# Three edits to the order of a round: the copy and the root of the newest pair go later, and one projection goes behind a transpose

## The chip, the core and the metric

The kernel runs on one core of one Trainium2 chip. A core has TensorE (PE) for matmuls, which write to PSUM; VectorE (DVE), ScalarE (ACT) and GpSimd (POOL) for everything else; and SyncE (SP), which here only issues DMA. Each engine runs its own list of instructions in order and waits at semaphores for the others. The metric is the device time of one execution in microseconds (us).

## The reference

The input is 32 sequences of 750 tokens with 256 channels, f32. Three parts follow one another:

```
h = low_pass(low_pass(x))            # two strided 8-tap filters: 750 -> 378 -> 192 tokens
h = h + attn(layernorm(h))           # RWKV
h = h + moe(layernorm(h))            # 8 experts, top 2

attn: k = x Wk^T, r = x Wr^T, v = r
      y = wkv scan over the tokens (running maximum, two decayed sums)
      out = (sigmoid(r) * y) Wo^T
moe:  logits = x Wr + b; two best experts, softmax over the two
      out = sum of gate * (relu(x W1 + b1) W2 + b2)
```

## The kernel before

The program has two stages. `tokens_to_experts` (lines 139 to 881) does the filters, the attention, both norms and the router, and writes token rows and lists of tokens for each expert. `experts` then gathers tiles and runs the feed-forward nets. Everything below is about the first stage.

It handles two sequences (a pair, 384 tokens) at a time, 16 pairs in all. The work is a pipeline of five steps, written by hand in each engine's function `body(p0, p1, p2, p3, p4)`. In a round p0 is the newest pair and p4 the oldest, four pairs behind; `rounds` calls the body 20 times, with missing pairs in the first and last four. Each engine runs its body's instructions in the order in which they are written; nothing reorders them.

- p0: PE filters the pair (conv_ps, L471, L477); ACT copies it to h (L390); DVE takes statistics (st, L581, mv, L586); ACT makes the reciprocal root rs from them (`root`, L363: lv, then rs); DVE makes nb from mv and rs (`shift`, L589).
- p1: ACT normalises h to xn (L375). PE transposes xn to kr_ps (L459), ACT copies it to xnT (L396). PE makes four projections kr(0) to kr(3) of it (L494): two halves of k into kpad, two of v, each copied out by ACT (`kr`, L361). They share two PSUM banks, so kr(2) waits for the copy of kr(0), kr(3) for that of kr(1).
- p2: the scan over the tokens. DVE: running maximum pp (L614), differences dl (L619). ACT: exponentials ey, es, er (L382, L399, L400) and clamps dist. DVE: t, e2sv, sums sbb and sa, denominators div, numerator num (L638 to L680). ACT: lnd and inv (L428, L431), the reciprocal of div.
- p3: DVE multiplies num and inv to oT (L629). PE projects it to wo_ps (L486, `project`). DVE adds h, giving h1 (L647; rows call the tile h), and takes its statistics; ACT makes the root, DVE shifts, ACT writes xs (L417); PE transposes xs to tp_ps and wo_ps; ACT copies to x2T (L425); PE makes the router's logits in cnt_ps (L529).
- p4: DVE chooses two experts in 25 small router steps. `route_to(k)` runs steps up to number k, `route_on` one more; they are laid between the larger instructions. Step 16 is `gate_sum` (ed1, L767), which needs ACT's exponential ed (L403). Step 17 is `places`, which needs PE's ranks. POOL then writes the lists by indirect DMA.

The wait ahead of the projection on PE is for oT; the one ahead of h1 on DVE is for wo_ps.

Of the kernel before, what the change touches and what calls it, by code (L numbers as in the profile page):

```python
# [23 lines left out]
ACT = mybir.ActivationFunctionType  # L24
# [114 lines left out]
def tokens_to_experts(nc, x, taps, taps_down, wkT, wrT, woT, decay, first, rw, rb, out, rows, lists, tables):  # L139
# [12 lines left out]
    with ctx:  # L152
# [95 lines left out]
        def tile_of_h(q, t):  # L248
            return h[:, bass.ds(q.at(3, t), 1), :].rearrange("p a c -> p (a c)")
# [98 lines left out]
        def _(act):  # L348
# [6 lines left out]
            def body(p0, p1, p2, p3, p4):  # L355
# [21 lines left out]
                if p2:  # L377
# [5 lines left out]
                    for n, (sign, bias) in enumerate(((1.0, nw), (-1.0, w))):  # L383
                        for k in range(HC):
                            a = slice(2 * k, 2 * k + 2)
                            act.activation(dist[:, n, a, :], dl[:, a, :], ACT.Relu, bias=bias[:, k:k + 1], scale=sign).then_inc(clamped, 1)
                if p0:
                    act.wait_ge(conv_done, p0.at(1, 1))
                    act.sem_inc(act_seen, 1)
                    act.activation(h[:, bass.ds(p0.at(3), 3), :], conv_ps[:, 0:3 * C].rearrange("p (t c) -> p t c", c=C),  # L390
                                   ACT.Copy).then_inc(h_taken, 1)
                if p1:
                    act.wait_ge(kr_done, p1.at(4))
                    for k in range(HC):
# [2 lines left out]
                if p2:  # L397
                    act.wait_ge(clamped, p2.at(4, 4))
                    act.activation(es[:, :, :, 1:TP], dist[:, :, :, :], ACT.Exp, scale=-1.0).then_inc(exps, 1)  # L399
                    act.activation(er[:, :, :], v[:, p2.s, :, 1:TP], ACT.Exp, scale=-1.0).then_inc(er_ready, 1)  # L400
                if p4:
                    act.wait_ge(route, p4.at(N_ROUTE, 14))
                    act.activation(ed[:, :], dm[:, :], ACT.Exp).then_inc(gate_exp, 1)  # L403
                if p1:
                    kr(0)
                    kr(1)
                if p0:
                    root(p0, ln1, N_LN1, 6, mv1[:, :, 1], lv1, rs1, rstd1)
                if p3:
                    root(p3, ln2, N_LN2, 7, mv2[:, :, 1], lv2, rs2, rstd2)  # L410
                if p1:
# [14 lines left out]
                if p2:  # L426
                    act.wait_ge(state, p2.at(N_STATE, 5))
                    act.activation(lnd[:, :, :], div[:, :, :], ACT.Ln).then_inc(inv_ready, 1)  # L428
                    act.wait_ge(inv_ready, p2.at(2, 1))
                    act.wait_ge(o_ready, p2.at(N_OUT))  # L430
                    act.activation(inv[:, :, :], lnd[:, :, :], ACT.Exp, scale=-1.0).then_inc(inv_ready, 1)  # L431
# [4 lines left out]
        def _(pe):  # L436
# [61 lines left out]
            def body(p0, p1, p2, p3, p4):  # L498
                if p0:
                    conv_first(p0)  # L500
                    conv_rest(p0)
                if p1:
                    if p1.first():
                        pe.wait_ge(loaded, 16 * 5)
                    pe.wait_ge(xn_ready, p1.at(3, 3))
                    pe.wait_ge(kr_taken, p1.at(4))
                    for k in range(HC):
                        transposes(xn, kr_ps[k], t1_done, k, True)
                if p3:
                    project(p3)  # L510
                if p4:
                    ranks(p4)
                if p1:
                    pe.wait_ge(t1_taken, p1.at(HC, HC))
                    for j in range(4):
                        kr(p1, j)
                if p3:
                    pe.wait_ge(xn2_ready, p3.at(3, 3))
                    pe.wait_ge(ln2, p3.at(N_LN2, 1))
                    pe.wait_ge(t2T_taken, p3.at(HC))  # L520
                    for k in range(HC):
                        transposes(xs[:, p3.s], x2_ps[k], t2T_done, k, False)
                if p3:
                    pe.wait_ge(t2T_taken, p3.at(HC, HC))
                    if not p3.first():
                        pe.wait_ge(route, p3.at(N_ROUTE, 19 - N_ROUTE))
                    for t in range(3):
                        for k in range(HC):
                            last = pe.matmul(cnt_ps[:, t * E:(t + 1) * E], x2T[:, k, t * P:(t + 1) * P], rws[:, k, :],  # L529
                                             start=k == 0, stop=k == HC - 1)  # L530
                    last.then_inc(lg_done, 1)
# [15 lines left out]
        def _(dve):  # L547
# [29 lines left out]
            def statistics(q, src, st, mv, done, n, at, step):  # L577
                dve.wait_ge(done, q.at(n, at))
                dve.sem_inc(stats_seen, 1)
                for t in range(3):  # L580
                    dve.bn_stats(st[:, t, :], src(t)).then_inc(done, 1)  # L581
                    step()
                for t in range(3):
                    dve.wait_ge(done, q.at(n, at + t + 1))
                    dve.sem_inc(stats_seen, 1)
                    dve.bn_aggr(mv[:, t, :], st[:, t, :]).then_inc(done, 1)  # L586
                    step()

            def shift(q, mv, rs, nb, roots, used, done):  # L589
                dve.wait_ge(roots, q.at(2, 2))  # L590
# [6 lines left out]
            def body(p0, p1, p2, p3, p4):  # L597
# [35 lines left out]
                if p2:  # L633
# [3 lines left out]
                    dve.wait_ge(state, p2.at(N_STATE))  # L637
                    dve.scalar_tensor_tensor(out=t2[:, :, :], in0=ey[:, :, :], scalar=CAP, in1=v[:, p2.s, :, 1:TP],  # L638
                                             op0=ALU.min, op1=ALU.mult).then_inc(state, 1)
                if p0:  # L640
                    dve.wait_ge(h_taken, p0.at(1, 1))
                    statistics(p0, lambda t: tile_of_h(p0, t), st1, mv1, ln1, N_LN1, 0, lambda: route_to(min(14, routed[0] + 2)))
                route_to(14)
                if p3:
                    dve.wait_ge(wo_done, p3.at(1, 1))
                    dve.wait_ge(h1_stored[p3.s], p3.slot_at(48))
                    dve.tensor_tensor(h1[:, p3.s], wo_ps[:, 0:3 * C].rearrange("p (t c) -> p t c", c=C),  # L647
                                      h[:, bass.ds(p3.at(3), 3), :], ALU.add).then_inc(ln2, 1)
                    route_to(15)
                    statistics(p3, lambda t: h1[:, p3.s, t, :], st2, mv2, ln2, N_LN2, 1, lambda: route_to(16))  # L650
                if p2:
                    dve.wait_ge(exps, p2.at(N_EXP, 3))
                    dve.wait_ge(seeded, p2.at(2, 2))
# [1 line left out]
                                      ALU.mult).then_inc(state, 1)  # L655
                if p3:
                    shift(p3, mv2, rs2, nb2, rstd2, xn2_ready, ln2)
                if p0:
                    shift(p0, mv1, rs1, nb1, rstd1, xn_ready, ln1)
                route_to(19)  # L660
                if p2:

# [7 lines left out]
                    route_to(22)  # L670
                    dve.wait_ge(er_ready, p2.at(1, 1))
                    dve.tensor_scalar(div[:, 1, :], er[:, :, :].rearrange("p a t -> p (a t)"), EMAX, 1.0, ALU.min, ALU.add).then_inc(state, 1)
                if p2:
                    dve.wait_ge(state, p2.at(N_STATE, 2))
                    dve.tensor_tensor_scan(flat(sa), e1s.rearrange("p a t -> p (a t)"), flat(e2sv), 0.0, ALU.mult, ALU.add).then_inc(state, 1)
                route_to(N_ROUTE)
                if p2:
                    dve.wait_ge(state, p2.at(N_STATE, 6))
                    dve.wait_ge(o_ready, p2.at(N_OUT))
                    dve.tensor_tensor(num[:, :].rearrange("p (a t) -> p a t", t=T), t2[:, :, :], sa[:, :, 0:T], ALU.add).then_inc(state, 1)  # L680
# [612 lines left out]
```

## Time and profile before

| | |
|---|---|
| median of 3 runs | 1094.29 us (1094.21 to 1095.18) |
| profiled execution | 1094.29 us, span 1092.1 us, granted TensorE clock 0.931 |
| busy in the span | PE 932.0, DVE 824.2, ACT 620.2, POOL 511.5 us |
| first stage | about the first 393 us |

The page shows the span in 40 slices, one digit each for tenths busy:

```profile
PE   6787878778855407999999999999999999999994
DVE  2689989989997636777778778778678678778762
ACT  2777777787775304555556555556555555456451
PEclk9889898999887557999999999999999999999998
```

The first 13 or so slices are the first stage: DVE fills them most. PEclk is the clock that TensorE was granted, in tenths of 2.4 GHz.

### The profile page before, as it was taken

The page shows a single profiled execution, that of the slowest core. Times are in us where ns is not written, and L with a number is a line of the kernel's source. Part 1 is how long each engine was busy: PE and PEld are TensorE (multiplying, and loading weights), DVE is VectorE, ACT ScalarE, POOL GpSimd, SP SyncE. Part 2 cuts the span into 40 slices and gives each one's busy share as a digit, 9 for nine tenths or more (in the row PEclk, how much of TensorE's full clock was granted, in tenths as well). Part 3 has the DMA queues.
Part 4 walks back from the last instruction along what each step waited for, and adds up shares of the span by engine and source line. Part 5 has one row for each costly group of instructions (what it writes and reads, how often), then busy time and mean ns, then how long its engine had stood idle before and what let it go on. Part 6 is the DMA issues. An engine that isn't in the chain of part 4 may idle for free. (4 is left out here: it accounts for less than half of the span.)

```text
span 1092.1 us, 19101 instructions
## 1 busy us (share of the span) xinstructions
PE 932.0 (85%) x5742; PEld 782.8 (72%) x5742; DVE 824.2 (75%) x2076; ACT 620.2 (57%) x1150; POOL 511.5 (47%) x462
## 2 busy tenths in 40 slices
PE   6787878778855407999999999999999999999994
PEld 4455555555544406998998998998998899899893
DVE  2689989989997636777778778778678678778762
ACT  2777777787775304555556555556555555456451
POOL 0003432342343434557457557457457557557424
PEclk9889898999887557999999999999999999999998
DMA  9223443443311326446556556556555556556413
GB/s 290 82 87 102 125 108 101 129 116 101 101 30 41 46 54 242 122 126 204 131 124 185 151 120 163 174 120 154 177 127 145 161 152 145 145 168 144 131 26 38
DMA packets 72695, 138.98 MB, mean 127 GB/s; under 512 B 11949, under 2 KB 63790, under 8 KB 68682
## 3 DMA queue, kind: packets, MB, share of 16 engines
q0 software_dynamic: 31136, 98.34, 34.0%
q1 hardware_dynamic: 41514, 40.08, 13.2%
q8 instruction: 23, 0.38, 0.1%
q14 instruction: 22, 0.18, 0.1%
HBM read 110.52 MB, written 27.86 MB: 127 GB/s over the span
## 5 line engine op out<-in xcount | busy, mean ns | idle before, releaser
L1089 ACT ACTIVATE hid<-hp,b 128x512 f32<-128x512 f32 (+1 forms) x248 | 158.8, 640 | 302.3 <-PE hp L1124 295.9
L1136 PE MATMUL acc<-whi,hhi 128*128 128x256 f32 x880 | 245.8, 279 | 0.0
L1136 PE MATMUL acc<-whi,hlo 128*128 128x256 f32 x880 | 245.8, 279 | 0.0
L1136 PE MATMUL acc<-wlo,hhi 128*128 128x256 f32 x880 | 245.3, 279 | 0.0
L1220 DVE CAST hhi<-hid 128x512 fp32r<-128x512 f32 (+1 forms) x248 | 107.1, 432 | 148.0 <-ACT hid L1089 147.2
L1051 POOL DMA_INDIRECT out_rows<-yout,dest x110 | 180.0, 1637 | 63.8 <-issue 51.6
L1124 PE MATMUL hp<-xhi,whi 128*128 128x512 f32 (+1 forms) x496 | 187.8, 379 | 10.0 <-DVE xlo L1167 7.7
L1124 PE MATMUL hp<-xlo,whi 128*128 128x512 f32 (+1 forms) x496 | 183.8, 371 | 0.0
L1124 PE MATMUL hp<-xhi,wlo 128*128 128x512 f32 (+1 forms) x496 | 183.6, 370 | 0.0
L1065 ACT ACTIVATE whi<-raw 128x512 fp32r<-128x512 f32 x248 | 154.7, 626 | 32.5 <-DMA raw<-in_ew,idx 32.5
L1136 PEld LDWEIGHTS acc<-wlo,hhi 128*128 128x128 f32 x880 | 165.3, 188 | 9.0
L1136 PEld LDWEIGHTS acc<-whi,hhi 128*128 128x128 f32 x880 | 165.1, 188 | 8.4
L1163 DVE TENSOR_TENSOR wlo<-raw,whi 128x512 fp32r<-128x512 f32 x248 | 169.4, 685 | 1.0 <-ACT whi L1065 1.0
L1136 PEld LDWEIGHTS acc<-whi,hlo 128*128 128x128 f32 x880 | 165.3, 188 | 0.0
L1222 DVE TENSOR_TENSOR hlo<-hid,hhi 128x512 fp32r<-128x512 f32 (+1 forms) x248 | 158.0, 637 | 8.5
L341 POOL DMA_INDIRECT expert_lists<-tid,slots x96 | 107.1, 1116 | 98.9 <-DVE slots L796 74.6
L1006 POOL DMA_INDIRECT xg<-token_rows,tid x110 | 112.2, 1020 | 54.8 <-issue 42.2
L1124 PEld LDWEIGHTS hp<-xhi,whi 128*128 128x128 f32 x496 | 93.7, 189 | 21.0 <-DVE wlo L1163 6.9
L1124 PEld LDWEIGHTS hp<-xlo,whi 128*128 128x128 f32 x496 | 93.5, 189 | 18.1
L1124 PEld LDWEIGHTS hp<-xhi,wlo 128*128 128x128 f32 x496 | 93.8, 189 | 8.7
L996 POOL DMA_INDIRECT raw<-in_ew,idx x31 | 32.4, 1045 | 127.3 <-issue 77.0
L486 PE MATMUL wo_ps<-wo,oT 128*128 128x256 f32 x192 | 55.3, 448 | 27.1 <-DVE oT L629 27.1
(187 smaller groups left out, 1449.9 us busy)
## 6 DMA issues: line engine op xcount, KB each, us to landing
xin<-in_x SPq DMA_DIRECT2D x32, 512.0 KB, 5.6
xin<-in_x SPq DMA_DIRECT2D x32, 256.0 KB, 5.8
token_rows<-xs SPq DMA_DIRECT2D x16, 259.0 KB, 2.6
out_rows<-h SPq DMA_DIRECT2D x16, 256.0 KB, 3.6
token_rows<-xs SPq DMA_DIRECT2D x32, 64.8 KB, 2.4
out_rows<-h SPq DMA_DIRECT2D x32, 64.0 KB, 3.7
xg<-token_rows,tid POOLq DMA_INDIRECT x110, 2.9
out_rows<-yout,dest POOLq DMA_INDIRECT x110, 4.0
```

What stands on the lines that cost most here:

```text
L341: pool.indirect_dma_start(lists, bass.IndirectOffsetOnAxis(slots[:, p4.s, c:c + 1], 0), tid[:, p4.s, c % 3:c % 3 + 1], None).then_inc(list ...
L486: last = pe.matmul(wo_ps[:, t * C:(t + 1) * C], oT[:, k, t * P:(t + 1) * P], wo[:, k, :], start=k == 0, stop=k == HC - 1)
L996: pool.indirect_dma_start(raw[:, j.s, :], None, ew, bass.IndirectOffsetOnAxis(idx[:, j.i, 0:1], 0)).then_inc(w_in[j.s], 16)
L1006: pool.indirect_dma_start(xg[:, j.s, r, :], None, rows, bass.IndirectOffsetOnAxis(tid[:, j.s, r:r + 1], 0)).then_inc(x_in[j.s], 16)
L1051: pool.indirect_dma_start(out[:, :], bass.IndirectOffsetOnAxis(dest[:, j.i, r:r + 1], 0), yout[:, j.s, r, :], None, compute_op=ALU.add).th ...
L1065: act.activation(whi[:, j.s, k * PIECE:(k + 1) * PIECE], raw[:, j.s, k * PIECE:(k + 1) * PIECE], ACT.Copy).then_inc(whi_done, 1)
L1089: act.activation(hid[:, c % 2, 0:j.r * P], hp[c % 2][:, 0:j.r * P], ACT.Relu, bias=b1[:, j.s, c:c + 1]).then_inc(hid_done, 1)
L1124: last = pe.matmul(hp[c % 2][:, 0:j.r * P], w_[:, j.s, at:at + P], x_[:, j.s, k, 0:j.r * P], start=n == 0, stop=n == 3 * HC - 1)
L1136: last = pe.matmul(acc_of(j, r), h_[:, c % 4, r * P:(r + 1) * P], w_[:, j.s, at:at + C], start=c == 0 and n == 0 and r % 2 == 0, stop=c == ...
L1163: dve.tensor_tensor(wlo[:, j.s, a], raw[:, j.s, a], whi[:, j.s, a].bitcast(F32), ALU.subtract).then_inc(wlo_done, 1)
L1220: dve.tensor_copy(hhi[:, c % 4, 0:j.r * P], hid[:, c % 2, 0:j.r * P]).then_inc(hhi_done, 1)
L1222: dve.tensor_tensor(hlo[:, c % 4, 0:j.r * P], hid[:, c % 2, 0:j.r * P], hhi[:, c % 4, 0:j.r * P].bitcast(F32), ALU.subtract).then_inc(hlo_ ...
```

## The change

Nothing is added to or taken from what is computed. Three groups of work move within the body, on ACT, PE and DVE.

1. ACT: the copy of h for p0 goes from ahead of xnT to between the copies of kr(0) and kr(1). ed for p4 goes from ahead of kr(0) to behind kr(1). The root of p0 goes from ahead of p3's root to between lnd and inv, at the end of the round.
2. PE: kr(3) goes from behind kr(2) to behind the transposes of xs, ahead of the logits.
3. DVE: the statistics of p0 go from ahead of h1 to ahead of the scan sa, and `shift` of p0 goes behind sa. Router steps are laid anew between: steps 5 to 13 follow t at once; 15, 16 and 17 stand within p3's statistics, and the last three within p0's.

```diff
@@ ACT @@
-                if p0:
-                    act.wait_ge(conv_done, p0.at(1, 1))
-                    act.sem_inc(act_seen, 1)
-                    act.activation(h[...], conv_ps[...], ACT.Copy).then_inc(h_taken, 1)
                 if p1:
                     ... (xnT)
                     act.activation(er[:, :, :], v[:, p2.s, :, 1:TP], ACT.Exp, scale=-1.0).then_inc(er_ready, 1)
+                if p1:
+                    kr(0)
+                if p0:
+                    act.wait_ge(conv_done, p0.at(1, 1))
+                    act.sem_inc(act_seen, 1)
+                    act.activation(h[...], conv_ps[...], ACT.Copy).then_inc(h_taken, 1)
+                if p1:
+                    kr(1)
                 if p4:
                     act.wait_ge(route, p4.at(N_ROUTE, 14))
                     act.activation(ed[:, :], dm[:, :], ACT.Exp).then_inc(gate_exp, 1)
-                if p1:
-                    kr(0)
-                    kr(1)
-                if p0:
-                    root(p0, ln1, N_LN1, 6, mv1[:, :, 1], lv1, rs1, rstd1)
                 if p3:
                     root(p3, ln2, N_LN2, 7, mv2[:, :, 1], lv2, rs2, rstd2)
...
                     act.activation(lnd[:, :, :], div[:, :, :], ACT.Ln).then_inc(inv_ready, 1)
+                if p0:
+                    root(p0, ln1, N_LN1, 6, mv1[:, :, 1], lv1, rs1, rstd1)
@@ PE @@
-                    for j in range(4):
+                    for j in range(3):
                         kr(p1, j)
...
                         transposes(xs[:, p3.s], x2_ps[k], t2T_done, k, False)
+                if p1:
+                    kr(p1, 3)
@@ DVE @@
                     dve.bn_aggr(mv[:, t, :], st[:, t, :]).then_inc(done, 1)
-                    step()
...
-                if p0:
-                    dve.wait_ge(h_taken, p0.at(1, 1))
-                    statistics(p0, ..., lambda: route_to(min(14, routed[0] + 2)))
                 route_to(14)
...
-                    route_to(15)
-                    statistics(p3, ..., lambda: route_to(16))
+                    route_on()
+                    statistics(p3, ..., route_on)
...
-                if p0:
-                    shift(p0, mv1, rs1, nb1, rstd1, xn_ready, ln1)
                 route_to(19)
...
                     dve.tensor_scalar(div[:, 1, :], ...)
+                if p0:
+                    dve.wait_ge(h_taken, p0.at(1, 1))
+                    statistics(p0, ..., route_on)
                 if p2:
                     ... (sa)
                 route_to(N_ROUTE)
+                if p0:
+                    shift(p0, mv1, rs1, nb1, rstd1, xn_ready, ln1)
```

DVE around h1, before, from the router step dm to the router step place. In these rows h is h1, ed is ed1, and st, mv and nb are those of p3, except for the first BN_AGGR and the second nb, which are p0's:

```order
L753 TENSOR_TENSOR dm<-m 128x3
L586 BN_AGGR mv<-st 128x2
L647 TENSOR_TENSOR h<-wo_ps,h 128x768
L757 TENSOR_SCALAR xs<-i 128x3
L581 BN_STATS st<-h 128x6
L762 CAST tid<-tok 128x3
L581 BN_STATS st<-h 128x6 x2
L586 BN_AGGR mv<-st 128x2 x3
L654 TENSOR_TENSOR e2sv<-es,v 128x772
L592 SCALAR_TENSOR_TENSOR nb<-mv,rs 128x3 x2
L767 TENSOR_SCALAR ed<-ed 128x3
L771 TENSOR_TENSOR place<-cnt_ps,region_ends 128x24
```

The same stretch after the change:

```order
L756 TENSOR_TENSOR dm<-m 128x3
L647 TENSOR_TENSOR h<-wo_ps,h 128x768
L760 TENSOR_SCALAR xs<-i 128x3
L585 BN_STATS st<-h 128x6
L765 CAST tid<-tok 128x3
L585 BN_STATS st<-h 128x6
L770 TENSOR_SCALAR ed<-ed 128x3
L585 BN_STATS st<-h 128x6
L774 TENSOR_TENSOR place<-cnt_ps,region_ends 128x24
L590 BN_AGGR mv<-st 128x2 x3
L654 TENSOR_TENSOR e2sv<-es,v 128x772
L595 SCALAR_TENSOR_TENSOR nb<-mv,rs 128x3
```

The router's ed and place have moved from behind nb into p3's statistics; p0's aggregate and nb have left the stretch.

ACT, the later part of a round before, from ed on. The first lv and rs are p0's, the second p3's:

```order
L403 ACTIVATE ed<-dm 128x3
L361 ACTIVATE kpad<-kr_ps 128x2x192 x2
L366 ACTIVATE lv<-mv,c_eps 128x3
L368 ACTIVATE rs<-lv 128x3
L366 ACTIVATE lv<-mv,c_eps 128x3
L368 ACTIVATE rs<-lv 128x3
L361 ACTIVATE v<-kr_ps 128x2x192
L417 ACTIVATE xs<-h,nb,rs 128x256 x3
L361 ACTIVATE v<-kr_ps 128x2x192
L425 ACTIVATE x2T<-tp_ps 128x384
L425 ACTIVATE x2T<-wo_ps 128x384
L428 ACTIVATE lnd<-div 128x1536
```

After the change, from ed on; kpad, h and kpad stand ahead of it. The first lv and rs are p3's, the second p0's:

```order
L407 ACTIVATE ed<-dm 128x3
L366 ACTIVATE lv<-mv,c_eps 128x3
L368 ACTIVATE rs<-lv 128x3
L361 ACTIVATE v<-kr_ps 128x2x192
L416 ACTIVATE xs<-h,nb,rs 128x256 x3
L361 ACTIVATE v<-kr_ps 128x2x192
L424 ACTIVATE x2T<-tp_ps 128x384
L424 ACTIVATE x2T<-wo_ps 128x384
L427 ACTIVATE lnd<-div 128x1536
L366 ACTIVATE lv<-mv,c_eps 128x3
L368 ACTIVATE rs<-lv 128x3
L433 ACTIVATE inv<-lnd 128x1536
```

ed now follows both kpad copies, and p0's root follows lnd.

PE from kr(0) to the logits, before:

```order
L494 MATMUL kr_ps<-xnT,wk 128x384 x4
L494 MATMUL kr_ps<-xnT,wr 128x384 x4
L459 MATMUL tp_ps<-ident,xs 128x128 x3
L459 MATMUL wo_ps<-ident,xs 128x128 x3
L529 MATMUL cnt_ps<-rws,x2T 128x8 x6
```

After the change:

```order
L496 MATMUL kr_ps<-xnT,wk 128x384 x4
L496 MATMUL kr_ps<-xnT,wr 128x384 x2
L461 MATMUL tp_ps<-ident,xs 128x128 x3
L461 MATMUL wo_ps<-ident,xs 128x128 x3
L496 MATMUL kr_ps<-xnT,wr 128x384 x2
L533 MATMUL cnt_ps<-rws,x2T 128x8 x6
```

The last two matmuls with wr are kr(3); they now stand behind the transposes of xs.

## Rows read from the trace of the kernel before

**Rows 1.** Stretches: us, then busy us (xinstructions) by engine, granted clock, DMA.

```profile
194.00:215.12 21.12, 15.24 (x86) 10.27 (x85) 19.23 (x54) 16.26 (x31) 7.54 (x9) 0.99 0.41 112
```

**Rows 2.** Timeline of DVE in one round: start us, us, engine line op.

```profile
199.26 0.94 DVE L638 SCALAR_TENSOR_TENSOR t<-ey,v 128x768 f32<-128x768 f32 x1
...
201.11 0.43 DVE L581 BATCH_NORM_STATS2 st<-h 128x6 f32 x1 [0.91 <-ACT h L390]
...
204.32 0.96 DVE L647 TENSOR_TENSOR h<-wo_ps,h 128x768 f32<-128x768 f32 x1
...
205.43 0.43 DVE L581 BATCH_NORM_STATS2 st<-h 128x6 f32<-128x256 f32 x1
...
206.91 0.96 DVE L654 TENSOR_TENSOR e2sv<-es,v 128x772 f32<-128x772 f32 x1
...
208.91 1.76 DVE L663 TENSOR_TENSOR_SCAN sbb<-es 128x772 f32<-128x772 f32 x1
...
212.22 1.76 DVE L675 TENSOR_TENSOR_SCAN sa<-es,e2sv 128x772 f32<-128x772 f32 x1
...
214.25 0.96 DVE L680 TENSOR_TENSOR num<-t,sa 128x768 f32<-128x768 f32 x1
...
215.12 1.76 DVE L614 TENSOR_TENSOR_SCAN pp<-wseq,kpad 128x772 f32<-128x772 f32 x1
```

**Rows 3.** Timeline of PE in the same round.

```profile
199.38 2.85 PE L486 MATMUL wo_ps<-wo,oT 128*128 128x256 f32 x12 [2.63 <-DVE oT L629]
...
204.00 2.82 PE L494 MATMUL kr_ps<-xnT,wk 128*128 128x384 f32 x8
...
210.32 0.54 PE L459 MATMUL tp_ps<-ident,xs 128*128 128x128 f32 x3 [0.93 <-ACT xs L417]
...
210.70 0.49 PE L459 MATMUL wo_ps<-ident,xs 128*128 128x128 f32 x3
...
211.96 1.50 PE L529 MATMUL cnt_ps<-rws,x2T 128*128 128x8 f32 x12 [0.77 <-ACT x2T L425]
```

**Rows 4.** Timeline of ACT in the same round.

```profile
199.96 0.79 ACT L390 ACTIVATE h<-conv_ps 128x768 f32 x1
...
205.56 0.49 ACT L361 ACTIVATE kpad<-kr_ps 128x384 f32<-128x384 f32 x1 [1.34 <-PE kr_ps L494]
...
206.85 0.49 ACT L361 ACTIVATE kpad<-kr_ps 128x384 f32<-128x384 f32 x1 [0.80 <-PE kr_ps L494]
...
207.67 0.28 ACT L366 ACTIVATE lv<-mv,c_eps 128x3 f32<-128x3 f32 x1
...
208.53 1.57 ACT L417 ACTIVATE xs<-h,nb,rs 128x256 f32<-128x256 f32 x3
...
211.35 0.48 ACT L425 ACTIVATE x2T<-wo_ps 128x384 f32<-128x384 f32 x1
...
212.33 1.48 ACT L428 ACTIVATE lnd<-div 128x1536 f32<-128x1536 f32 x1 [0.49 <-DVE div L672]
```

**Rows 5.** Timeline of DVE in the first round without p0.

```profile
326.95 0.17 DVE L720 TENSOR_TENSOR oh<-cand,i 128x24 f32<-128x24 f32 x1
...
328.55 0.15 DVE L753 TENSOR_TENSOR dm<-m 128x3 f32<-128x3 f32 x1
...
331.26 0.96 DVE L647 TENSOR_TENSOR h<-wo_ps,h 128x768 f32<-128x768 f32 x1 [2.56 <-PE wo_ps L486]
```

**Rows 6.** Stretches around two projections.

```profile
47.20:52.66 5.46, 0.87 (x6) 0.64 (x6) 5.29 (x7) 4.45 (x8) 0.00 (x0) 0.83 0.00 2
...
52.66:57.60 4.94, 4.94 (x12) 3.95 (x13) 2.22 (x7) 4.81 (x8) 0.00 (x0) 0.50 0.00 0
...
199.38:202.23 2.85, 2.85 (x12) 2.19 (x12) 1.91 (x6) 2.85 (x6) 2.55 (x2) 1.00 0.45 134
```

**Rows 7.** Timeline of ACT and DVE in the first rounds.

```profile
29.86 0.49 ACT L361 ACTIVATE v<-kr_ps 128x384 f32<-128x384 f32 x1 [0.80 <-PE kr_ps L494]
...
41.88 0.16 DVE L592 SCALAR_TENSOR_TENSOR nb<-mv,rs 128x3 f32<-128x3 f32 x1 [3.20 <-ACT rs L368]
```

More of the change, by code:

```diff
@@ L386, in body @@
                             act.activation(dist[:, n, a, :], dl[:, a, :], ACT.Relu, bias=bias[:, k:k + 1], scale=sign).then_inc(clamped, 1)
-                if p0:
-                    act.wait_ge(conv_done, p0.at(1, 1))
-                    act.sem_inc(act_seen, 1)
-                    act.activation(h[:, bass.ds(p0.at(3), 3), :], conv_ps[:, 0:3 * C].rearrange("p (t c) -> p t c", c=C),
-                                   ACT.Copy).then_inc(h_taken, 1)
                 if p1:
@@ L400, in body @@
                     act.activation(er[:, :, :], v[:, p2.s, :, 1:TP], ACT.Exp, scale=-1.0).then_inc(er_ready, 1)
+                if p1:
[3 more added lines that the diff above has]
+                    act.sem_inc(act_seen, 1)
+                    act.activation(h[:, bass.ds(p0.at(3), 3), :], conv_ps[:, 0:3 * C].rearrange("p (t c) -> p t c", c=C),
+                                   ACT.Copy).then_inc(h_taken, 1)
+                if p1:
+                    kr(1)
                 if p4:
@@ L428, in body @@
                     act.activation(lnd[:, :, :], div[:, :, :], ACT.Ln).then_inc(inv_ready, 1)
+                if p0:
+                    root(p0, ln1, N_LN1, 6, mv1[:, :, 1], lv1, rs1, rstd1)
+                if p2:
                     act.wait_ge(inv_ready, p2.at(2, 1))
@@ L639, in body @@
                                              op0=ALU.min, op1=ALU.mult).then_inc(state, 1)
-                if p0:
-                    dve.wait_ge(h_taken, p0.at(1, 1))
-                    statistics(p0, lambda t: tile_of_h(p0, t), st1, mv1, ln1, N_LN1, 0, lambda: route_to(min(14, routed[0] + 2)))
                 route_to(14)
@@ L648, in body @@
                                       h[:, bass.ds(p3.at(3), 3), :], ALU.add).then_inc(ln2, 1)
-                    route_to(15)
-                    statistics(p3, lambda t: h1[:, p3.s, t, :], st2, mv2, ln2, N_LN2, 1, lambda: route_to(16))
+                    route_on()
+                    statistics(p3, lambda t: h1[:, p3.s, t, :], st2, mv2, ln2, N_LN2, 1, route_on)
                 if p2:
@@ L672, in body @@
                     dve.tensor_scalar(div[:, 1, :], er[:, :, :].rearrange("p a t -> p (a t)"), EMAX, 1.0, ALU.min, ALU.add).then_inc(state, 1)
+                if p0:
+                    dve.wait_ge(h_taken, p0.at(1, 1))
+                    statistics(p0, lambda t: tile_of_h(p0, t), st1, mv1, ln1, N_LN1, 0, route_on)
                 if p2:
```

## The prediction

> **What bounds the kernel now.** I read the page's slices first: VectorE (DVE), ScalarE (ACT) and TensorE (PE) are all half used in the first third, and the change touches only that third. There the work goes in rounds: five pairs of sequences in flight, each in another stage, so a round ends when every engine has done its share. I then read one steady round by stretches, from one scan of pp to the next. From 194.00 to 215.12 DVE is busy 19.23 us, ACT 16.26, PE 15.24 of 21.12 [rows 1]: DVE sets the round. I take this round for all twelve that have five live pairs.
>
> The timeline of DVE shows what it loses. It waits 0.91 us for the copy of h before the first statistics, and a little for the rs of both norms, inside the 2.00 us between e2sv and sbb that hold 1.3 us of work [rows 2]. Everything else is back to back. Below I count from the round's start: R+x is 194.00+x.
>
> PE and ACT have slack, and it is not spread evenly. PE's projection wo_ps waits for oT (its row shows 2.63 us of gap) and runs to R+8.23 [rows 3]. h1 needs it only at R+10.32 [rows 2], 2.1 us later. That 2.1 us, which the statistics of p0 now fill, is the hidden cover that matters here.
>
> **The change part by part.** No arithmetic is added or dropped. DVE loses the 0.91 us wait, since h is now copied long before its statistics stand in its order. What fills 2.1 us in front of h1 is gone too.
>
> *The first half of the round.* After t, whose issue ends at R+6.1, DVE now has nine router steps that each wait for the one before. The drain rounds already run them so: from oh at 326.95 to dm at 328.55, eight steps in 1.60 us [rows 5]. With the ninth they end at R+7.9. Then h1 waits for wo_ps, as the drain shows it doing (idle 2.56 us, released by wo_ps) [rows 5]. The projection is not moved by anything, so h1 starts at R+8.26: 2.06 us earlier than before. So far the change wins 2 us, and has deferred 1.75 us of p0's statistics and router steps.
>
> *The gate step.* ed1 (the sum that needs ACT's ed) now stands in the middle of p3's statistics. DVE reaches it 1.85 us after h1 starts (0.88 add, 0.23 to the first statistics, two of 0.34, a small step), at R+10.1. ed itself has gone behind both kpad copies on ACT. PE can start the kr matmuls when the projection is through, R+8.25. From their start to the first kpad copy is 205.56-204.00 = 1.56, to the second 1.29 more [rows 3, 4]. The copies fall at R+9.8 and R+11.1; the copy of h, 0.79 us [rows 4], fits between. ed follows the second after 0.39 (0.49 less 0.1 that neighbours overlap) and lasts 0.2: ready at R+11.7. DVE therefore waits **1.6 us** where it waited for nothing. Behind that wait stand the last statistics, the aggregates, e2sv and the root of p3, and ACT's xs behind that. From h1 to e2sv was 2.59 us [rows 2]; the part behind ed1 is 0.95 with ed1 and place: e2sv at R+12.65. With 0.88 and three small steps nb2 stands at R+13.55 and sbb at R+13.85. The root of p3 on ACT (0.28 and 0.20 with their steps, 0.55 [rows 4]) is ready before, at R+13.2, under e2sv.
>
> *The second half: a new chain through PE.* The fourth kr matmul now stands behind the transposes of xs, and ACT's order is kr(2), xs, kr(3), x2T twice, lnd, root of p0, inv. So: xs at R+13.85, 1.57 us long; transposes 0.22 behind its end, as 210.32 stands behind 208.53+1.57 [rows 3, 4], at R+15.65; two sets, 0.38 apart; kr(3) at R+16.4; its copy 1.56 later at R+17.95; x2T and x2T 0.39 each; lnd at R+19.15 (before: R+18.33 [rows 4]) for 1.4; the root of p0 at R+20.55 and 0.55 long; nb1 on DVE at R+21.1; num 0.1 later; and 0.87 to the next pp, as between 214.25 and 215.12. **R+22.05.**
>
> DVE's own arrival at nb1: sbb at 13.85; 3.31 to the place of sa [rows 2] = 17.15; p0's statistics with three router steps and the aggregates 1.75; sa at 18.9; 1.68 on, R+20.6. So nb1 waits 0.5 us for ACT, and ACT's chain sets the round. Against 21.12 that is +0.93 a round, twelve rounds: **+11.2**.
>
> *What else is moved.* SP stores h1 two us earlier, the router's slots come 1.2 us earlier for POOL, POOL's seed of v comes 2 us later (R+18), but its next reader stands in the next round behind R+26. The conv of the next pair starts at R+20.8, not R+19.4; ACT wants its transposes only at R+28, so this is covered by 2.5 us at full clock; if it ran at half clock throughout, the cover would be gone and up to 1 us would show. These I cost at nothing.
>
> *Ends of the pipeline.* In round 1 pp of round 2 stands behind the root of p0, and that now stands behind kr(3), whose copy is at 29.86 [rows 7]: nb1 at 30.8 and pp 2.6 us later than now. In round 2 the 3.20 us that nb waits at 41.88 [rows 7] go to the end of the round, where part is covered: -1.7. In round 3 the chain of the second half appears at once: +2.5. In the first round without p0 ed1 waits 1.6 us, a part covered: +1.2. Together **+4.6**, an estimate from those rows; from 0 to +8.
>
> *TensorE's clock.* Sum so far +15.8, at 2.4 GHz. In the round of 194.00 the granted clock is 0.99. The new order leaves PE without matmuls from R+12.5 (end of kr(2)) to R+15.65, 3.2 us, and right behind come the transposes and kr(3), now on the chain. Near rows, both sides: the stretch 47.20 to 52.66 had 0.87 us of PE work, and the projection behind it ran at 1.2 GHz, clock 0.50, 4.94 us and more instead of 2.85. The stretch before 199.38 had a gap of 2.63 us behind dense work, and the projection kept 1.00 [rows 3, 6]. The new gap is longer than the one that cost nothing, and what follows it, 0.75 us of transposes and 1.30 of kr(3), is thin until the conv. I take the slow level for 13 of the 14 rounds that hold both. At half clock 2.05 us grow by 1.5 (the ratio 4.94/2.85) to 2.05 (twice); I take 1.75: **+22.8**. At no low round it is 0; if all 14 pay twice, +28.7.
>
> The Trainium skill, TensorE: Matmul & The Clock Gate, section "HAM oscillation — how this bites in real kernels", describes a loop whose recurring wait drops the clock again in each pass, and charges half of the throttled time. By that rule kr(3) and the transposes cost 2.05 us in each of 14 rounds, which would put the sum near +44.5; by the row where a gap of 2.63 us left the clock alone it would be +15.8.
>
> **Sum.** 11.2+4.6+22.8 = +38.6 on the profiled execution. Its own time, 1094.29 us with a span of 1092.1, equals the median of the runs. 1094.3+38.6 = **1133 us**. The expert stage behind gets the same tables and is not touched.
>
> **The rivals.**
> - *The clock holds* (chance 0.22). For it: the 2.63 us gap in front of the projection in each steady round, clock 1.00 behind it. Against: 3.2 us is longer, and the chain has a second gap of 1.7 us under the copy of kr(3), x2T. Then only the chain counts: 1094.3+15.8 = 1110 us.
> - *The clock falls on the projection as well* (0.09). A low stretch that reaches the projection adds 2.1 us to h1 and everything behind. In half of twelve rounds: 13 us on top, 1146.
> - *DVE gets its waits back, faster* (0.05). If ed is there when DVE comes to ed1, and kr(3) is copied before div is done (R+17.15), DVE alone sets the round: 21.12-0.91-0.34 = 19.9 us, twelve times 1.25 less: 1094.3-15+2 = 1081 us. It decides at R+10.1: the second kpad copy would have to be over by then, with a projection that ends at R+8.23. I see 1.6 us missing.
> - *Wins and waits cancel* (0.04): if the order of waits costs 0.9 us less than laid out in the second half, 1094.
>
> **How the numbers follow.** My case has 0.60, with a range of its own from 1125 to 1141 (1.5 to 2.05 us for 11 to 14 rounds, ends 0 to +8). The range 1107 to 1143 takes in the clock case and leaves out most of the 1146 case and the two below. Two parts in a thousand, 2.2 us, is what a measurement here can tell: faster 0.05, same 0.04, slower 0.91.
>
> **What would show it.** Steps: DVE's ed1 waits about 1.6 us for ACT's ed; h1 starts at R+8.3; the first statistics of p0 wait for nothing; ACT's copy of kr(3) waits over 2.5 us (over 4 at half clock) for PE; nb1 waits for rs; the pp scans stand 22.0 us apart at full clock and near 24 where the granted clock is 0.5 between R+15.6 and R+19. The prediction is wrong if the pp scans stand 21 us or less apart, if ed1 does not wait, or if the clock over the transposes is 1.00 in most rounds.

## The result, and the profile after

| | before | after |
|---|---|---|
| median | 1094.25 us | 1123.12 us (1120.25 to 1124.64, 4 runs) |
| ratio to before | | 1.0263, 95% interval 1.0248 to 1.0276 |
| profiled execution | 1094.29 us, span 1092.1 | 1119.51 us, span 1117.4 |
| granted TensorE clock | 0.931 | 0.913 |
| from the first pp to the last | 28.34 to 341.73 | 30.50 to 368.25 |
| mean distance of pp scans, twelve rounds with five pairs | 21.07 us | 22.97 us |

The kernel became 2.6% slower. The span of the profiled execution grew by 25.3 us: 22.7 in the twelve full rounds, 2.2 ahead of the first pp, 0.4 in the rounds between it and the first full one, 1.2 in the round after the last full one, and -1.2 behind the last pp. The profiled execution is the shortest one of the changed kernel, 3.6 us under the median, so what is added up from it is 25 us and not 29.

The page after the change, parts 1 and 2 (busy time, then the span in 40 slices). Busy time has hardly moved, except for PE: 947.9 against 932.0 us for the same 5742 matmuls, which then ran at a lower clock.

```profile
PE 947.9 (85%) x5742; PEld 791.6 (71%) x5742; DVE 819.9 (73%) x2076; ACT 618.0 (55%) x1150; POOL 516.2 (46%) x462
...
PEclk9888879887987655999999999999999999999997
```

The stretches of one full round after the change, answering [rows 1]: the whole round, the gap on PE, and the work right behind the gap. Columns: stretch, us, busy us (xinstructions) of PE, PEld, DVE, ACT and POOL, granted clock, DMA share, GB/s.

```profile
183.72:207.24 23.52, 18.32 (x90) 12.05 (x88) 18.89 (x55) 16.14 (x31) 8.41 (x10) 0.86 0.39 112
...
196.50:199.24 2.74, 0.00 (x0) 0.01 (x1) 2.74 (x7) 2.28 (x6) 0.00 (x0) 1.00 0.00 0
...
199.24:202.00 2.76, 2.74 (x9) 2.15 (x10) 2.76 (x11) 0.00 (x0) 0.00 (x0) 0.52 0.18 63
```

DVE was busy 19.23 of 21.12 us [rows 1] and is busy 18.89 of 23.52 now: it no longer sets the round. PE's clock is 1.00 in the gap and 0.52 right behind it, close to the level of 1.2 GHz.

DVE's timeline in that round (start us, us, engine, line, operation, tiles; in brackets the idle time before it and its releaser), answering [rows 2]:

```profile
192.20 0.96 DVE L647 TENSOR_TENSOR h<-wo_ps,h 128x768 f32<-128x768 f32 x1 [0.60 <-PE wo_ps L488]
...
195.42 0.18 DVE L770 TENSOR_SCALAR ed<-ed 128x3 f32<-128x3 f32 x1 [1.29 <-ACT ed L407]
...
200.69 0.42 DVE L585 BATCH_NORM_STATS2 st<-h 128x6 f32 x1
...
206.19 0.16 DVE L595 SCALAR_TENSOR_TENSOR nb<-mv,rs 128x3 f32<-128x3 f32 x1 [2.24 <-ACT rs L368]
...
207.24 1.76 DVE L617 TENSOR_TENSOR_SCAN pp<-wseq,kpad 128x772 f32<-128x772 f32 x1
```

All three new waits of the prediction are there: 0.60 us ahead of h1, 1.29 us for ACT's ed, 2.24 us for rs. The statistics of p0 wait for nothing.

PE's timeline, answering [rows 3], and ACT's, answering [rows 4]:

```profile
199.26 0.81 PE L461 MATMUL tp_ps<-ident,xs 128*128 128x128 f32 x3 [3.20 <-ACT xs L416]
...
200.50 2.58 PE L496 MATMUL kr_ps<-xnT,wr 128*128 128x384 f32 x4
...
204.50 1.50 PE L533 MATMUL cnt_ps<-rws,x2T 128*128 128x8 f32 x12 [1.42 <-ACT x2T L424]
```

```profile
203.12 0.49 ACT L361 ACTIVATE v<-kr_ps 128x384 f32<-128x384 f32 x1 [4.09 <-PE kr_ps L496]
...
204.25 1.50 ACT L427 ACTIVATE lnd<-div 128x1536 f32<-128x1536 f32 x1
...
205.96 0.20 ACT L368 ACTIVATE rs<-lv 128x3 f32<-128x3 f32 x1
```

This is the chain: the transposes wait for xs, kr(3) stands behind them, ACT's copy of kr(3) waits 4.09 us for it, and x2T, lnd and the root of p0 stand behind the copy. From the transposes to the copy it takes 203.12-199.26 = 3.86 us here and 2.20 us in the rounds in which the clock stays at 2.4 GHz.

In four of the twelve rounds (those that start at 92.76, 160.95, 253.45 and 276.75) the projection begins 0.8 to 1.1 us later than in the others. The stretches below show how: in the round before one of them the clock falls later. They begin in the last matmul of kr(3) at 156 us and end with the filter of the next pair, in the round that starts at 160.95:

```profile
156.00:158.80 2.80, 1.38 (x5) 0.59 (x3) 2.51 (x8) 1.97 (x4) 1.26 (x2) 0.50 0.67 156
158.80:160.95 2.15, 2.15 (x13) 2.13 (x14) 1.04 (x3) 2.12 (x4) 1.81 (x2) 0.50 0.88 78
...
163.00:165.00 2.00, 2.00 (x12) 1.23 (x9) 1.97 (x5) 1.14 (x3) 1.43 (x2) 0.50 0.95 295
165.00:168.00 3.00, 3.00 (x21) 2.07 (x19) 2.86 (x12) 2.83 (x7) 2.63 (x2) 0.96 0.02 0
```

The clock is 0.50 over the logits and the filter of the next pair, which PE has to finish ahead of the projection.

The twelve rounds show a pattern. The four with a late projection follow those in which the way from the transposes to the copy took 2.88 to 3.18 us, so in which the clock fell late; behind the five rounds of 3.45 to 3.86 us and the three of about 2.20 us the projection is on time. And those three, the only ones in which kr(3) kept the full clock, are three of the four with a late projection, where PE had no idle time ahead of it.

### The profile page after: what moved, and what is told of

Same layout as the page of the kernel before. It is cut to its first block and busy times, and to the rows that moved or that the text cites. A ratio compares the mean times of both kernels' runs of the same rounds, so it can differ in the third digit from the quotient of the medians.

```text
span 1117.4 us, 19101 instructions
## 1 busy us (share of the span) xinstructions
PE 947.9 (85%) x5742; PEld 791.6 (71%) x5742; DVE 819.9 (73%) x2076; ACT 618.0 (55%) x1150; POOL 516.2 (46%) x462
## 5 line engine op out<-in xcount | busy, mean ns | idle before, releaser
L341 POOL DMA_INDIRECT expert_lists<-tid,slots x96 | 111.8, 1165 | 46.9 <-issue 27.8
L473 PE MATMUL conv_ps<-xin,filt 128*64 128x256 f32 x320 | 68.2, 542 | 2.6 <-DVE wseq L574 1.3
```

What stands on the lines that cost most here:

```text
L341: pool.indirect_dma_start(lists, bass.IndirectOffsetOnAxis(slots[:, p4.s, c:c + 1], 0), tid[:, p4.s, c % 3:c % 3 + 1], None).then_inc(list ...
L473: pe.matmul(conv_ps[rows_, b * C:(b + 1) * C], filt[:, blocks[n], rows_], xin[:, q.s, b, blocks[n], :], start=n == 0, stop=n == len(blocks ...
```

## The experiments

Each was timed beside the kernel before, whose median was 1093.25 us in e1 to e4, 1092.29 us in e5 to e8 and 1093.05 us in e9 and e10. "R" is a round's start, its pp scan.

### e1: kr(3) back in front

The changed kernel, with kr(3) issued behind kr(2) again:

```diff
-                    for j in range(3):
+                    for j in range(4):
                         kr(p1, j)
...
-                if p1:
-                    kr(p1, 3)
```

> The changed kernel with one edit undone: on TensorE kr(3) stands ahead of the transposes of xs again. Theory (the chain xs, transposes, kr(3), its copy, x2T, lnd, root of p0 sets the round, and the half clock falls into its gap): VectorE sets the round again, with its wait of 1.3 us for ed left in; pp scans 21.4 to 21.6 us apart instead of 22.97, ScalarE's wait for kr(3) gone; about 1105 us. Rival (the wait for ed in the statistics is the price, the chain behind it was hidden anyway): rounds stay near 22.7 us, about 1120 us.

Measured: 1097.83 us, ratio 1.0048 (1.0035 to 1.0062). The full rounds from the third on are 21.12 to 21.15 us. DVE still waits for ed, and nothing waits ahead of nb:

```profile
183.29 0.96 DVE L645 TENSOR_TENSOR h<-wo_ps,h 128x768 f32<-128x768 f32 x1 [0.60 <-PE wo_ps L488]
186.51 0.18 DVE L768 TENSOR_SCALAR ed<-ed 128x3 f32<-128x3 f32 x1 [1.29 <-ACT ed L407]
```

This one edit takes back 25 of the 29 us, 7 us more than I had expected: the rounds are 0.3 to 0.5 us shorter than worked out. They are as long as those of the kernel before: the waits of 0.60 and 1.29 us stand in place of 0.91 us for the copy of h and 0.34 us for rs, and DVE is busy 0.5 us less (18.74 us in this round against 19.23 [rows 1]).

### e2: ed back in front

The changed kernel, with ACT's ed ahead of kr(0), kr(3) still late:

```diff
+                if p4:
+                    act.wait_ge(route, p4.at(N_ROUTE, 14))
+                    act.activation(ed[:, :], dm[:, :], ACT.Exp).then_inc(gate_exp, 1)
                 if p1:
                     kr(0)
```

> The changed kernel with one edit undone: on ScalarE ed stands ahead of kr(0) again, kr(3) stays behind the transposes. Theory (two waits in series, ed 1.3 us and kr(3)): the wait of ed1 is gone, xs starts 1.3 us earlier and the chain behind it too, gap on TensorE down from 3.2 to 1.9 us, so the clock falls less often; pp scans 20.9 to 21.6 us apart, about 1103 us. Rival (only the chain through kr(3) counts and its clock): 22.4 us, about 1115 us.

Measured: 1097.98 us, ratio 1.0051 (1.003 to 1.0073). Rounds of 20.55 to 21.98 us, mean 21.19, and about 20.9 where neither kr(3) nor the projection is held up. The wait for ed is gone, and xs starts 0.95 us earlier. Undoing this edit alone is worth 25 us as well, so the two are not parts of a sum: both together give 36 us (e3), not 50. Seen from e3, where both are undone, each of the two costs 11 us alone and both together cost 36. What both undoings do is shorten one and the same chain (ed, root of p3, xs, transposes, kr(3), copy, lnd, root of p0) and with it the gap on PE:

```profile
234.10 0.52 PE L461 MATMUL tp_ps<-ident,xs 128*128 128x128 f32 x3 [2.23 <-ACT xs L416]
```

It is 2.23 us here against 3.20 after the change, and kr(3) ran slow in two of the twelve full rounds and not in nine. In e1, where kr(3) stands ahead of the gap, it is 1.92 us.

### e3: both undone

The rest of the change stays: the late copy, statistics, root and shift of p0, and the new places of the router steps.

> Both undone: kr(3) ahead of the transposes and ed ahead of kr(0), while the copy of h, the statistics and the root of p0 stay late. Theory: only the good part of the change is left, VectorE is back to back but for 0.5 us ahead of h1; pp scans 20.5 us apart, which is 0.6 less than in the kernel before; ends of the pipeline cost some 3 us, so about 1088 us. Rival (the late statistics themselves cost, by the router steps that now wait for each other): 21.1 us and more, 1095 to 1100 us.

Measured: 1086.89 us, ratio 0.9938 (0.9916 to 0.9961): faster than the kernel before. The edits that are left are a gain; the two undone here turned it into a loss. But the rounds come in two kinds, 19.76 and 21.4 us, mostly in turn. PE's projection in a short and in a long one:

```profile
157.45 2.85 PE L488 MATMUL wo_ps<-wo,oT 128*128 128x256 f32 x12 [1.34 <-DVE oT L630]
...
177.21 4.54 PE L488 MATMUL wo_ps<-wo,oT 128*128 128x256 f32 x12 [3.03 <-DVE oT L630]
```

```profile
174.00:177.21 3.21, 0.18 (x3) 0.01 (x1) 3.18 (x10) 2.44 (x5) 2.30 (x4) 1.00 0.95 318
177.21:181.75 4.54, 4.54 (x19) 3.64 (x19) 2.25 (x10) 3.65 (x7) 2.61 (x2) 0.62 0.03 2
```

Behind an idle time of 3.03 us the projection runs at the low level and takes 1.69 us more, which is the difference of the rounds. Behind 1.34 us it does not. What differs ahead of the two is the filter. At the start of the short round (152.07) it ran at half clock, ended late and left PE little to wait; at the start of the long one (171.83) it ran at full clock. Stretch, us, PE busy, granted clock, DMA share, GB/s:

```profile
152.00:154.00 2.00, 2.00 (x12) 0.50 0.51 163
...
172.00:174.00 2.00, 2.00 (x16) 1.00 0.84 233
```

So a slow filter, which costs nothing here, keeps PE busy and saves the projection, and a fast one does not: the rounds take turns. It holds in all twelve full rounds: the five long ones begin with the filter at full clock, the seven short ones with it at half clock.

### e4: the gap filled

The changed kernel as it is, with five matmuls that compute nothing of use in the gap of PE:

```diff
                     for j in range(3):
                         kr(p1, j)
+                if p0 and p3:
+                    pe.wait_ge(h_taken, p0.at(1, 1))
+                    for _ in range(5):
+                        pe.matmul(conv_ps[:, 768:1024], wk[:, 0, 0:P], wk[:, 1, 0:256], start=True, stop=True)
```

> The changed kernel with five extra matmuls of 128x256 on TensorE between kr(2) and the transposes of xs, in rounds with p0 and p3, into columns that nothing reads; 2.1 us of work at full clock in a gap of 3.2. Theory (half clock on the transposes and kr(3) costs 0.9 us a round and shifts the projection in some): granted clock over them 1.00, copy of kr(3) 2.2 us behind the first transpose in each round, pp scans 21.8 to 21.9 us apart, about 1109 us. Rival (the time comes from order alone): unchanged or longer, 1122 us and more.

Measured: 1106.97 us, ratio 1.0137 (1.0112 to 1.0163), 16 us faster than the changed kernel. PE in one round, and the round's stretch:

```profile
211.68 2.32 PE L522 MATMUL conv_ps<-wk 128*128 128x256 f32 x10
215.03 0.54 PE L461 MATMUL tp_ps<-ident,xs 128*128 128x128 f32 x3 [1.03 <-ACT xs L416]
...
215.74 1.46 PE L496 MATMUL kr_ps<-xnT,wr 128*128 128x384 f32 x4
```

```profile
199.51:221.35 21.84, 17.18 (x96) 12.02 (x94) 18.89 (x54) 16.11 (x31) 8.63 (x9) 0.98 0.39 116
```

kr(3) takes 1.46 us in place of 2.58, and the full rounds from the third on are 21.82 to 21.86 us, but for one of 22.68. The clock has not stopped falling: in seven of the twelve rounds the filter at the start still runs at half clock, and only in the one of 22.68 us does that hold the projection up. This run parts the loss. Against the kernel before, the changed one is 28.9 us longer and this one 13.7, so about 15 us are TensorE's clock and 14 the new order itself; the profiled spans give 13.0 and 12.3.

### e5: kr(3) late, alone

The kernel before with the second edit of the change and nothing else.

> The kernel before with one edit alone: kr(3) issued behind the transposes of xs on TensorE; ACT's and DVE's order are those of before. Theory (the late kr(3) costs only through the chain xs, transposes, kr(3), its copy, x2T, lnd, root of p0, and here xs starts at about 12.5 us of a round against 13.7 in the changed kernel, since ed1 waits for nobody, and the root of p0 is not behind lnd): kr(3)'s copy at about 17 to 18.6 us of the round, lnd before 19.8, a round of 21.1 to 21.3 us at full clock with up to 0.4 more where kr(3) runs at half clock, so 1094 to 1100 us. Rival (the late kr(3) costs as much by itself as it was worth in the changed kernel, where taking it back gave 25 us): 1115 us or more, rounds of 22.5 us and over.

Measured: 1108.92 us, ratio 1.0154 (1.0137 to 1.0171). Neither theory gave that. Half of the rounds are as short as before, 21.12 to 21.17 us, though kr(3) is copied at R+19.5 and lnd starts at R+20.6, against R+18.33 [rows 4]. So in this order the late kr(3) is on no path that sets a round. The other half are 23.4 us, the first of them 22.9. PE and the stretches at the start of a long one, which reach back into the round before:

```profile
177.09 2.72 PE L531 MATMUL cnt_ps<-rws,x2T 128*128 128x8 f32 x12 [1.42 <-ACT x2T L425]
179.74 4.11 PE L471 MATMUL conv_ps<-xin,filt 128*64 128x256 f32 x17
...
185.36 0.88 PE L459 MATMUL kr_ps<-ident,xn 128*128 128x128 f32 x6
186.07 2.76 PE L486 MATMUL wo_ps<-wo,oT 128*128 128x256 f32 x12
```

```profile
175.30:183.64 8.34, 6.92 (x31) 4.88 (x32) 8.09 (x16) 7.90 (x13) 5.34 (x6) 0.50 0.85 227
```

The late kr(3) pushes logits and filter behind it, both run at 0.50, and the filter of the next pair becomes a path: the projection begins at R+8.72 in place of R+5.38, and h1 at R+12.60 in place of R+10.32. It is the two together that cost: at half clock alone the filter ran in the kernel before as well, and nothing waited for it there (see below). My theory had taken this cover for safe, as the prediction had.

### e9: e5 with the gap filled

> e5 (the kernel before with only kr(3) late) plus five matmuls of 128x256 that compute nothing, behind kr(2), as in e4. Theory (the late kr(3) lies on no path that sets the round: e5's short rounds are 21.15 us as in before, and its long ones of 23.45 us are those in which the filter of the newest pair runs at half clock): all rounds at 21.1 to 21.2 us, 1092 to 1096 us. Rival (the chain over kr(3) costs time by itself): rounds of 22 us and more, 1104 us or more.

Measured: 1096.86 us, ratio 1.0028 (1.0002 to 1.0054). Eight of the twelve rounds are 21.12 to 21.17 us, one is 22.59. So with kr(3) at full clock in every round the late kr(3) alone costs little, 4 us, and 12 to 13 of its 17 us were the clock's, paid by the filter. The range was missed by 0.9 us; a fall of the clock is still left in one round.

### e6: work ahead of the projection

e3 with four matmuls that compute nothing, issued while PE waits for oT:

```diff
             def project(q):
-                pe.wait_ge(o_ready, q.at(N_OUT, 3))
                 pe.wait_ge(ln2, q.at(N_LN2))
+                for _ in range(4):
+                    pe.matmul(wo_ps[:, 0:C], wo[:, 0, 0:P], wo[:, 1, :], start=True, stop=True)
+                pe.wait_ge(o_ready, q.at(N_OUT, 3))
```

> e3 (the change without the late kr(3) and without the late ed) plus work that computes nothing: four matmuls of 128x256 into wo_ps ahead of the projection, in the time in which TensorE waits for oT. Theory (in e3 the rounds of 21.4 us differ from those of 19.76 only by a projection at half clock): no round above 20.0 us, the projection never at half clock, 13 rounds at 19.8 us, so 6 or 7 rounds get 1.65 us back: 1086.9 - 10.5 = 1076 us, 1074 to 1080. Rival (the added matmuls hold the projection up, or the long rounds have another cause): 1085 us or more, rounds still alternating.

Measured: 1082.65 us, ratio 0.9899 (0.9876 to 0.9922). It helped by 4 us and not by 10, and the rounds still alternate, 19.6 and 21.5 us. The projection takes 2.86 us in the short round read and 2.75 in the long one. In the long rounds it is late instead: the clock has fallen on the logits of the round before, behind two short waits, and the filter ran at half clock.

```profile
184.16 0.52 PE L461 MATMUL tp_ps<-ident,xs 128*128 128x128 f32 x3 [0.99 <-ACT xs L416]
184.51 0.49 PE L461 MATMUL wo_ps<-ident,xs 128*128 128x128 f32 x3
185.78 2.33 PE L533 MATMUL cnt_ps<-rws,x2T 128*128 128x8 f32 x12 [0.77 <-ACT x2T L424]
```

```profile
186.00:186.50 0.50, 0.50 (x6) 0.73 1.03 354
186.50:187.00 0.50, 0.50 (x4) 0.50 0.85 238
```

The second fence has the columns of PE's stretches in e3: the clock falls at about 186.3 us, on the logits.

### e10: three fills

e6 with four more behind kr(3) and three ahead of the logits, in the two waits of 0.99 and 0.77 us:

```diff
                     for j in range(4):
                         kr(p1, j)
+                if p0 and p3:
+                    pe.wait_ge(h_taken, p0.at(1, 1))
+                    for _ in range(4):
+                        pe.matmul(conv_ps[:, 768:1024], wk[:, 0, 0:P], wk[:, 1, 0:256], start=True, stop=True)
...
                         transposes(xs[:, p3.s], x2_ps[k], t2T_done, k, False)
+                if p0 and p3:
+                    for _ in range(3):
+                        pe.matmul(conv_ps[:, 768:1024], wk[:, 0, 0:P], wk[:, 1, 0:256], start=True, stop=True)
```

> e6 plus more matmuls that compute nothing: four of 128x256 behind kr(3) and three ahead of the logits, in TensorE's idle 0.99 us and 0.77 us there. Theory (e6's long rounds of 21.47 us come from a clock that falls on the logits of the round before and stays down through the filter): no long rounds, all at 19.6 to 19.9 us, 1069 to 1076 us. Rival (the added work holds transposes and logits up, or the clock falls elsewhere): 1081 us or more.

Measured: 1074.03 us (1072.55 to 1075.45), ratio 0.9821 (0.9805 to 0.9838). Every full round is 19.62 to 19.69 us, with a clock of 1.00:

```profile
164.80:184.48 19.68, 19.31 (x112) 14.48 (x108) 18.65 (x54) 16.03 (x32) 9.62 (x8) 1.00 0.45 120
184.48:204.16 19.68, 19.31 (x112) 14.47 (x108) 18.67 (x55) 15.98 (x31) 9.63 (x8) 1.00 0.40 122
```

This is the best version of the study: 1.8% below the kernel before, 4.4% below the changed one. DVE is busy 18.65 of 19.68 us, so it sets the round again, but for 0.5 us that h1 still waits for the projection.

### e7 and e8: router steps first, without and with fill

e7 is the kernel before, with one more line and one step a turn in place of two:

```diff
+                route_to(10)
                 if p0:
                     dve.wait_ge(h_taken, p0.at(1, 1))
-                    statistics(p0, ..., lambda: route_to(min(14, routed[0] + 2)))
+                    statistics(p0, ..., lambda: route_to(min(14, routed[0] + 1)))
```

> The kernel before with DVE's router steps up to 10 laid ahead of the statistics of p0, so that they stand in its wait of about 0.9 us for the copy of h; nothing else changed. Theory (a round of before is set by DVE, and that wait is its largest idle time): 0.6 to 0.85 us of each of 14 rounds come back, rounds of 20.3 us, 1082 to 1087 us. Rival (the round is set by the chain over PE and ACT to h1, and the wait only moves to h1): within 2 us of before, a new wait of 0.6 us or more ahead of h1.

Measured: 1082.84 us, ratio 0.9908 (0.9891 to 0.9924), as the theory had it. The 0.91 us wait of [rows 2] is now full of router steps, which wait for nobody outside DVE, and only 0.29 us is left of it:

```profile
155.29 0.43 DVE L581 BATCH_NORM_STATS2 st<-h 128x6 f32 x1 [0.29 <-issue]
```

So most of the wait that the change removed by moving work on two engines could be had by moving a few router steps. The full rounds from the third on are 20.05 to 20.22 us, and 21.0 in three. In all three PE waits 2.62 or 2.63 us ahead of the projection, which then takes 4.38 to 4.51 us.

e8 puts e6's four matmuls ahead of the projection of e7.

> e7 plus the four added matmuls of e6, which compute nothing. Theory (in before TensorE's clock stays at its full level through the rounds, so the added work has nothing to win): within 2 us of e7. Rival (with shorter rounds the projection falls to half clock in some of them in e7, as in e3): e8 is 3 us or more below e7.

Measured: 1082.95 us, ratio 0.9916 (0.9899 to 0.9933). The same time, as the theory said, but not for its reason. Its premise, a full clock through the rounds of the kernel before, was wrong (see below), and the long rounds have not gone: there are three, now of 21.5 us, with a projection that starts at R+7.6 behind a filter at half clock, as in e6. One gap filled hands the fall on to the next place.

## Why the prediction was right, and where not

1133 us was forecast, in a range of 1107 to 1143; 1123.12 was measured. Direction and mechanism held; the term of the clock was too large. The case itself had a range of 1125 to 1141 us and missed by 2 us; by its own terms (rounds +11.2, ends 0 to 8, clock 16.5 to 28.7) that range comes to 1122 to 1142. The measured time lies between this case and the rival with the full clock, 1110 us.

- *Wait ahead of h1, R+8.26:* R+8.48, behind a wait of 0.60 us. Right to 0.2 us.
- *Wait for ed, 1.6 us:* 1.27 to 1.29 us in the later full rounds, 1.50 in the two first. The end of it was exact (ed1 at R+11.70 against R+11.7), DVE came 0.3 us later.
- *e2sv R+12.65, xs R+13.85, transposes R+15.65:* R+12.55, 13.71, 15.52. Right.
- *Round at full clock 22.05 us, +0.93:* e4 shows 21.82 to 21.86, +0.7, and nb1 waits 0.58 us where 0.5 was said. The twelve rounds of e4 are 8.9 us longer than those before (261.8 against 252.9), 0.8 of it in its one long round, where +11.2 was said.
- *Ends, +4.6:* +2.6 in the changed kernel (the span's 25.3 less 22.7). Ahead of the last pp it is +3.8, and one round there holds 1.6 us of the clock (23.54 us against 21.94 in e4), so about +2 is the order's; e4 has +2.1 there. Behind the last pp stand -1.2 us, and +1.3 in e4. The 0 to +8 held it.
- *The clock, +22.8: this term was mis-sized.* It was put at 1.75 us in 13 of 14 rounds. Against 21.82 us a round the twelve full rounds of the changed kernel hold 275.6-261.8 = 13.8 us more, and the round ahead of them 1.6: 15 us, as by the times of e4. On kr(3) the fall struck in nine of twelve rounds, not nearly all, and it cost 0.7 to 1.7 us there, not 1.75, since the clock fell at different points from one round to the next: 10.9 us in all (37.3 us from transposes to copy in twelve rounds, less twelve times 2.20). In four rounds it held up the projection by some 1 us each, over the filter.
- *The next pair's filter, costed at nothing, "up to 1 us would show" at half clock:* it showed, some 1 us in each of these four rounds. The bound was about right and the cost left out of the sum. What was held up was the projection, which stands behind the filter and the transposes on PE, where the prediction had only looked at when ACT wants the transposes. In e5, where the filter stands later in relation to h1's chain, it is the whole loss: 2.3 us in every other round.
- *The rivals.* "The clock holds", 1110 us, is what e4 made: 1106.97. "The clock falls on the projection as well" did not come in the changed kernel, where PE waits only about 0.5 us for oT (with the filter that late), but in e3 it did (4.54 us in place of 2.85). "DVE gets its waits back" asked for an early ed and an early kr(3); e3 is that kernel: rounds of 19.76 us against the 19.9 worked out, where the projection kept the full clock.

One reading was wrong. The prediction took the round of 194.00 for all twelve, and gave the rival with the full clock "the 2.63 us gap in front of the projection in each steady round, clock 1.00 behind it". The length holds: ten of the twelve full rounds are 21.12 to 21.16 us. The clock and the gap do not. Of the kernel before:

```profile
215.12:236.27 21.15, 16.91 (x86) 10.93 (x84) 19.22 (x54) 16.27 (x31) 7.49 (x9) 0.90 0.37 112
215.00:217.00 2.00, 2.00 (x13) 1.14 (x11) 1.88 (x2) 1.81 (x4) 1.63 (x2) 0.50 0.60 134
```

```profile
93.86 4.24 PE L486 MATMUL wo_ps<-wo,oT 128*128 128x256 f32 x12 [2.56 <-DVE oT L629]
...
220.51 2.85 PE L486 MATMUL wo_ps<-wo,oT 128*128 128x256 f32 x12 [0.95 <-DVE oT L629]
```

The granted clock is 0.99 in two of the twelve full rounds (194.00 and 299.69) and 0.90 to 0.92 in the other ten. In nine of these the filter at the start of the round runs at half clock, as from 215 to 217 us above, and leaves a gap of 1.12 us or less ahead of the projection; in the tenth the gap is 2.56 us and the clock falls on the projection, 4.24 us in place of 2.85. None of it made h1 wait. So the clock fell in nearly every round before the change too, where nothing on the path to the next round stood behind it. What the change did is to open a gap just ahead of transposes and a kr(3) that such a path now runs over.

The Trainium skill, TensorE: Matmul & The Clock Gate, "HAM oscillation — how this bites in real kernels", has a recurring wait that lowers the clock anew in each pass. The trace agrees on the mechanism (0.52 behind a wait of 3.20 us) but not on each pass: kr(3) was at full clock in three rounds of twelve, with a wait of 2.8 us or more ahead of it there too. The same page, "A second HAM failure mode: psum-queue depth-cycling", says that in another kernel frequent short idle times between groups of matmuls make the clock go up and down. That fits e6, where the clock fell behind waits of 0.99 and 0.77 us, and e10, where it stayed at 1.00 once they were filled.

Open: why the clock fell in some rounds of the changed kernel and not in others, and earlier in some than in others, with the same waits. The runs show where it fell, what went with it (the late projections), and what took the falls away, but not what decides between two equal rounds.

## What to carry to other kernels

Before moving an instruction on an in-order engine, list what stands behind it and who waits for that: each of ed and kr(3) cost 11 us when it alone was late (e1, e2 against e3), and together they cost 36, since they made one chain over DVE, ACT and PE that replaced DVE as the bound. In a pipeline whose TensorE is not full, look at what runs behind each of its idle times, even where nobody waits for them: a low clock is free as long as no path stands on it. Read the granted clock in every round and not in one, and judge a matmul that is moved by the work queued behind it at half clock, not only by its own wait. And look for the cheapest cover of a wait first: a few small steps that depend on nothing filled 0.9 us that a large reordering had been made for.

## What the runs showed of the hardware

- Matmuls that compute nothing made the kernel faster: 16 us in e4, 12 in e9, 13 from e3 to e10, by keeping the granted clock at 1.00 where a path ran over the matmuls. In e4 and e9 one filled place was enough for that, with the clock of a round still at 0.85 to 0.95 in seven rounds of each; in e6 and e8 one place filled moved the fall to another that counted, and with three filled (e10) it was 1.00 in every full round.
- A fall of the clock can keep a rhythm of two rounds (e3: 19.76 and 21.44 us; e5: 21.15 and 23.45; e6: 19.61 and 21.47). In e3 the trace shows why: the low stretch changes how long PE waits behind it.
- Equal gaps did not always give equal clocks: 2.63 us ahead of a projection left 1.00 in the kernel before [rows 3, 6], 2.56 us in the same kernel was followed by a projection of 4.24 us, and 2.62 us in e7 by one of 4.51 us.
